# Probabilities sent through DRAM and turned by VectorE instead of being turned by TensorE

### Which function is being tuned?

```
q, k, v = split_heads(x @ Wq + bq), split_heads(x @ Wk + bk), split_heads(x @ Wv + bv)
scores  = q @ k^T / sqrt(64) + beta * adj
scores  = where(adj > 0, scores, -9e15)
out     = layernorm(x + merge_heads(softmax(scores) @ v))      # eps 1e-5, no gain or bias
```

### What does the change do?

The probabilities of a pair are written by four DMAs to a DRAM buffer, one for every 32 queries, and read back by a fifth so that each partition holds 32 by 32 blocks of the transpose. VectorE turns the blocks with one operation of 1024 elements a partition, behind the maxima and the sums of its stage. ScalarE rounds the high half from SBUF and GpSimd takes the low half, which was VectorE's. The scale of 2^15 goes into the exponent's bias as a lift of 3.99, by one more small ScalarE operation a half. The sums over keys come three stages behind the projections and follow the scores, in two banks in place of one. The work on x and the layer norm lies otherwise over the stages, and SyncE's DMAs are issued stage by stage.

```diff
...
     HIGHEST = 3e38
-    P_SCALE = 2.0 ** 15
+    P_LIFT = 3.99
     EXPONENT = 0x7F800000
     VS = HD + 2
     BANKS = 4
...
     V_TILES = [[(0, 0), (1, 0)], [(2, 0)], [(3, 0)], [(0, 1)], [(1, 1)], [(2, 1), (3, 1)]]
-    X_TURNS = [[], [], [0, 1], [2, 3], [4, 5], []]
-    X_CHUNKS = [[], [], [], [0, 1], [2, 3], [4, 5]]
+    X_TURNS = [[], [], [0, 1, 2], [3, 4], [5], []]
+    X_CHUNKS = [[], [], [], [0, 1, 2], [3, 4], [5]]
+    LN_GRAPHS = [[0, 1], [2, 3]]
     V_AT, Q_AT, K_AT = {}, [], []
     at = 0
     for hp in range(PAIRS):
...
+        probs = in_piece(0, 1024, 1024, F32, "p (j h g b) -> p j h g b", j=4, h=2, g=GB)
+        p_mixed = in_piece(0, 2048, 1024, F32, "p (j h g b) -> p j h g b", j=4, h=2, g=GB)
+        p_turned = in_piece(0, 3072, 1024, F32, "p (j h g b) -> p j h g b", j=4, h=2, g=GB)
+        p_moved = nc.dram_tensor("p_moved", [4, BLOCK, 4, 2 * GB * BLOCK], F32, kind="Internal").ap()
         y_odd = within(C, 4, F32, "p (g d) -> p g d", g=GB)
         xT_odd = within(C + 4, 4, F16, "p (e c r) -> p e c r", e=2, c=C)
...
+            def move_probs(i, hp):
+                wait_alone(sp, exp_ready, halves(i, hp, 1))
+                wait_alone(sp, p_loaded, i.count(PAIRS * 16, hp * 16))
+                for a in range(4):
+                    queries = slice(a * BLOCK, (a + 1) * BLOCK)
+                    sp.dma_start(p_moved[:, :, a, :].rearrange("j r n -> r j n"),
+                                 probs[queries, :, :, :, :].rearrange("p j h g b -> p j (h g b)"))\
+                      .then_inc(p_written, 16)
+                wait_alone(sp, p_is_turned, stages(i, hp) - 1)
+                wait_alone(sp, p_written, i.count(PAIRS * 64, hp * 64 + 64))
+                sp.dma_start(p_mixed.rearrange("p j h g b -> p (j h g b)"),
+                             p_moved.rearrange("j r a n -> (j r) (a n)")).then_inc(p_loaded, 16)
+            def stage(i, hp, first, last, far):
+                scored = stage_before(i, hp, 1, first)
+                if hp == PAIRS - 1 and not first:
+                    store_y(i.before())
+                if scored:
+                    move_probs(*scored)
+                if hp == 0 and not last:
+                    load_adj(i)
+                if hp == 4 and far and not last:
+                    load_next_x(i)
+                if hp == PAIRS - 1 and not last:
+                    load_y(i, first)
             def group(i, first=False, last=False, far=True):
-                if not last:
-                    load_adj(i)
-                if not first:
-                    store_y(i.before())
-                if far and not last:
-                    load_next_x(i)
...
                 sp.dma_start(x_in[:, g, :], x[g]).then_inc(x_first[g], 16)
             group(Group(GROUPS - 3, 0, 1))
             group(Group(GROUPS - 2, 0, 0), far=False)
             group(END, last=True)
+            move_probs(END, PAIRS - 1)
             for part in range(2):
                 sp.wait_ge(normed, GROUPS + part)
                 sp.dma_start(out_g[GROUPS - 1][:, 2 * part:2 * part + 2, :], y[1][:, 2 * part:2 * part + 2, :])\
...
+                pool.tensor_tensor(lo, p_turned[:, :, half, :, :], hi, ALU.subtract).then_inc(pT_split, 1)
             def group(i, first=False, last=False):
                 for hp in range(PAIRS):
-                    summed = stage_before(i, hp, 2, first)
+                    turned, summed = (stage_before(i, hp, n, first) for n in (2, 3))
+                    if 1 <= hp < 3:
+                        fill_y(i, range(2 * hp - 2, 2 * hp))
+                    qk_rest(i, hp, 0)
                     if summed:
-                        add_to_y(*summed, 0)
-                    qk_rest(i, hp, 0)
+                        for half in range(2):
+                            add_to_y(*summed, half)
+                    if turned:
+                        for half in range(2):
+                            pT_rest(*turned, half)
                     qk_rest(i, hp, 1)
-                    if summed:
-                        add_to_y(*summed, 1)
-                    if hp < 2:
-                        fill_y(i, range(2 * hp, 2 * hp + 2))
             pool.memset(ident[:, :], 0.0).then_inc(ident_zeroed, 1)
             pool.wait_ge(ident_zeroed, 1)
...
-            def transpose_probs(i, hp, half):
-                pe.wait_ge(exp_ready, halves(i, hp, half))
-                since(pe, pT_split, halves(i, hp, half) - 1)
-                for g in range(GB):
-                    done = pe.transpose(pT_ps[:, g * N:(g + 1) * N], probs[:, half, g, :], ident[:, :])
-                done.then_inc(pT_ready, 1)
             def spread_x(i):
                 pe.wait_ge(x_step, i.count(X_STEPS, 7))
...
                 pe.wait_ge(pT_split, halves(i, hp, half))
-                since(pe, attn_scaled, halves(i, hp, half) - 1)
+                since(pe, attn_scaled, halves(i, hp, half) - 2)
                 if hp % (PAIRS // 2) == 0 and half == 0:
                     pe.wait_ge(proj_free, tiles(i, V_AT[(GB - 1, 2 * hp // PAIRS)]))
-                if spread:
-                    spread_x(i.next())
                 h = 2 * hp + half
                 for g in range(GB):
-                    to = attn_ps[:, g * VS:g * VS + HD + 1]
+                    to = attn_ps[half][:, g * VS:g * VS + HD + 1]
                     p_hi, p_lo = pT_hi[:, half, g, :], pT_lo[:, half, g, :]
                     pe.matmul(to, p_hi, v_hi[:, g, h, 0:HD + 1], start=True, stop=False)
                     pe.matmul(to[:, 0:HD], p_hi, v_lo[:, g, h, :], start=False, stop=False)
...
             def stage(i, hp, first, last):
-                scored, summed = (stage_before(i, hp, n, first) for n in (1, 2))
+                scored, summed = (stage_before(i, hp, n, first) for n in (1, 3))
                 if hp == 0:
                     if first:
                         pe.wait_ge(proj_free, FIRST_TILES)
                     project_v(i, tile, first)
                 if hp == 1 and first:
                     pe.wait_ge(w_step, OTHERS_SCALED - 3)
-                    pe.matmul(attn_ps[:, :2 * P], ones_b[:, :], diag[:, 0:2, :].rearrange("p a b -> p (a b)"),
+                    pe.matmul(attn_ps[0][:, :2 * P], ones_b[:, :], diag[:, 0:2, :].rearrange("p a b -> p (a b)"),
                               start=True, stop=True).then_inc(w_spread, 1)
-                if summed:
-                    transpose_probs(*summed, 0)
                 project(i, hp, 0, first)
-                if summed:
-                    attend(*summed, 0, spread=hp == 2 and not last)
-                    transpose_probs(*summed, 1)
                 if scored:
                     scores(*scored)
+                if hp == 2 and not last:
+                    spread_x(i.next())
+                if summed:
+                    attend(*summed, 0)
+                    attend(*summed, 1)
                 project(i, hp, 1, first)
-                if summed:
-                    attend(*summed, 1)
             def group(i, first=False, last=False):
                 for hp in range(PAIRS):
...
             def exps(i, hp, half):
                 act.wait_ge(negmax_ready, halves(i, hp, half))
+                act.activation(lifted[:, half * GB:(half + 1) * GB], negmax[:, half * GB:(half + 1) * GB], ACT.Identity,
+                               bias=lift[:, 0:1]).then_inc(max_lifted, 1)
+                act.wait_ge(max_lifted, halves(i, hp, half))
                 for g in range(GB):
                     at = half * GB + g
-                    done = act.activation(probs[:, half, g, :], probs[:, half, g, :], ACT.Exp,
-                                          bias=negmax[:, at:at + 1], scale=-1.0)
+                    done = act.activation(probs[:, :, half, g, :], probs[:, :, half, g, :], ACT.Exp,
+                                          bias=lifted[:, at:at + 1], scale=-1.0)
                 done.then_inc(exp_ready, 1)
             def pT_hi_of(i, hp, half):
-                act.wait_ge(pT_ready, halves(i, hp, half))
-                act.activation(pT_hi[:, half, :, :], pT_ps[:, :].rearrange("p (g n) -> p g n", n=N),
-                               ACT.Copy, scale=P_SCALE).then_inc(pT_rounded, 1)
+                if half == 0:
+                    act.wait_ge(p_is_turned, stages(i, hp))
+                since(act, attn_ready, halves(i, hp, half) - 2)
+                act.activation(pT_hi[:, half, :, :].rearrange("p g (j b) -> p j g b", b=BLOCK),
+                               p_turned[:, :, half, :, :], ACT.Copy).then_inc(pT_rounded, 1)
             def stds(i, graphs, part):
                 act.wait_ge(var_ready, i.count(1, part + 1))
...
             def stage(i, hp, first, last):
-                scored, summed = (stage_before(i, hp, n, first) for n in (1, 2))
+                scored, turned = (stage_before(i, hp, n, first) for n in (1, 2))
                 for tile in V_TILES[hp]:
                     v_rounded(i, tile)
```

(155 more changed lines are left out.)

1 line of the change is left out of this document (removed).

### What does the profiler show before the change?

How to read it: one execution, slowest core, us unless ns; L and a number is a source line. 1 busy time by engine, 2 the same in 40 slices (tenths; PEclk the granted TensorE clock), 3 DMA queues, 4 the chain that set the end, 5 groups by cost and what they waited for, 6 DMA issues and landing times.

```text
span 2794.7 us, 62634 instructions
## 1 busy us (share of the span) xinstructions
PE 2739.2 (98%) x22331; PEld 1571.5 (56%) x22331; DVE 2116.6 (76%) x6655; ACT 1274.9 (46%) x2869; POOL 985.1 (35%) x911
## 2 busy tenths in 40 slices
PE   5999999999999999999999999999999999999997
PEld 2555555555555555555555555555555555555554
DVE  7777777777777777777777777777777777777765
ACT  2544444444444444444444444444444444444434
POOL 1333333333333333333333333333333333333332
PEclk7999999999999999999999999999999999999998
DMA  6211222202222112222022221122221122220211
GB/s 182 49 32 43 73 73 73 56 24 67 73 73 73 37 37 72 73 73 69 25 54 73 73 73 44 30 73 72 73 69 32 46 73 73 73 47 27 73 47 46
DMA packets 444930, 170.83 MB, mean 61 GB/s; under 512 B 384928, under 2 KB 410528, under 8 KB 444640
## 3 DMA queue, kind: packets, MB, share of 16 engines
q1 hardware_dynamic: 444464, 166.48, 23.8%
q0 software_dynamic: 176, 0.40, 0.1%
HBM read 116.53 MB, written 50.33 MB: 60 GB/s over the span
## 4 chain that ended last, share of the span: by engine, by line
PE 97%; DVE 2%; ACT 0%; issue 0%; DMA 0%; POOL 0%; SPq 0%; POOLq 0%; DVEq 0%; ACTq 0%
PE proj_ps L477 18%; PE proj_ps L478 18%; PE proj_ps L479 18%; PE proj_ps L496 9%; PE proj_ps L495 9%; PE proj_ps L497 9%; PE pT_ps L525 6%; PE score_ps L510 5%; PE attn_ps L545 2%; PE attn_ps L547 2%; PE attn_ps L546 2%; DVE w_max L722 0%; DVE w_lo L727 0%; DMA x_in<-in_x_dram 0%; DVE v_max L722 0%
## 5 line engine op out<-in xcount | busy, mean ns | idle before, releaser
L654 ACT ACTIVATE w_raw<-w_raw,negmax 128x128 f32<-128x128 f32 x1536 | 490.5, 390 | 261.0 <-DVE negmax L927 256.9
L660 ACT ACTIVATE w_raw<-pT_ps 128x512 f16<-128x512 f32 x384 | 228.9, 596 | 671.1 <-PE pT_ps L525 671.1
L419 POOL TENSOR_TENSOR k_lo<-qk,k_hi 128x512 f16<-128x512 f32 x192 | 246.2, 1282 | 722.4 <-ACT k_hi L621 722.4
L927 DVE CUSTOM_DVE_ANT_0 w_raw<-score_ps,mask,s_back 128x128 f32<-128x128 f32 x1536 | 445.9, 347 | 36.9 <-PE score_ps L510 33.8
L477 PE MATMUL proj_ps<-xT_even,w_hi 128*128 128x512 f16 x1152 | 439.1, 381 | 6.3 <-DVE w_lo L727 6.3
L478 PE MATMUL proj_ps<-xT_even,w_hi 128*128 128x512 f16 x1152 | 438.0, 380 | 0.0
L479 PE MATMUL proj_ps<-xT_even,w_lo 128*128 128x512 f16 x1152 | 437.8, 380 | 0.0
L477 PE MATMUL proj_ps<-w_raw,w_hi 128*128 128x512 f16 x1152 | 437.6, 380 | 0.0
L478 PE MATMUL proj_ps<-w_raw,w_hi 128*128 128x512 f16 x1152 | 436.6, 379 | 0.0
L479 PE MATMUL proj_ps<-w_raw,w_lo 128*128 128x512 f16 x1152 | 436.6, 379 | 0.0
L910 DVE SCALAR_TENSOR_TENSOR v_lo<-proj_ps,v_hi 128x384 f16<-128x384 f32 x256 | 142.7, 558 | 295.7 <-ACT v_hi L628 295.1
(11 more groups left out here) (119 smaller groups left out, 5484.0 us busy)
## 6 DMA issues: line engine op xcount, KB each, us to landing
x_in<-in_x_dram SPq DMA_DIRECT2D x128, 384.0 KB, 6.8
y_even<-in_x_dram SPq DMA_DIRECT2D x16, 1536.0 KB, 8.2
w_raw<-in_x_dram SPq DMA_DIRECT2D x16, 1536.0 KB, 9.0
out_dram<-y_even SPq DMA_DIRECT2D x16, 1536.0 KB, 6.0
out_dram<-w_raw SPq DMA_DIRECT2D x15, 1536.0 KB, 6.0
adj_in<-in_adj_dram SPq DMA_DIRECT2D x32, 256.0 KB, 2.8
w_raw<-in_L_gnn_Wv_dram SPq DMA_DIRECT2D x6, 384.0 KB, 9.6
w_raw<-in_L_gnn_Wq_dram SPq DMA_DIRECT2D x6, 384.0 KB, 7.7
```

The lines of the kernel that those rows point to most:

```text
L419: pool.tensor_tensor(lo[:, hp % 2, :], qk32[:, is_k, :], hi[:, hp % 2, :], ALU.subtract).then_inc(qk_ready, 1)
L654: done = act.activation(probs[:, half, g, :], probs[:, half, g, :], ACT.Exp, bias=negmax[:, at:at + 1], scale=-1.0)
L660: act.activation(pT_hi[:, half, :, :], pT_ps[:, :].rearrange("p (g n) -> p g n", n=N), ACT.Copy, scale=P_SCALE).then_inc(pT_rounded, 1)
L927: done = dve.tensor_tensor_reduce(probs[:, half, g, :], score_ps[half][:, rows], mask[:, i.parity, g, :], s_back[:, i.parity:i.parity + 1] ...
```

### What were the times without the change?

| | before |
|---|---|
| time, median of 3 runs | 2796.76 us (2796.25 to 2796.81) |
| profiled execution, its own time | 2796.52 us |
| its span in the trace | 2794.7 us |
| TensorE matmul busy | 2739.2 us (98%) |
| VectorE busy | 2116.6 us (76%) |
| ScalarE busy | 1274.9 us (46%) |
| GpSimd busy | 985.1 us (35%) |
| mean granted TensorE clock | 0.99 |
| large DMA queue, share of 16 engines | 23.8%, 166.48 MB |
| one load of x blocks, 384 KB, issue to landing | 6.8 us |
| one store of a group's output, 1536 KB, issue to landing | 6.0 us |
| one load of adj, 256 KB, issue to landing | 2.8 us |

### What happened to the run time?

Change in run time: -3.9%.

The kernel takes 2687.59 us (median of 4 runs, 2686.31 to 2689.01) where the kernel before takes 2796.78 us: a ratio of 0.961 (0.9593 to 0.9627), 109 us less. TensorE is busy 169 us less, and idle 59 us more.

What follows compares the result with a forecast made beforehand. The prediction took TensorE to bound the kernel: 2797 - 195 (transposes removed) + 30 (queue delay) + 12 (end) = about 2644 us, taken as 2638 us for delay possibly hidden, between 2600 and 2710 us.

Steps and rivals of the forecast that it cites:

- That TensorE bounded the kernel and the work would come off the path: The chain that ended last runs almost wholly through TensorE; moving the probabilities' turn off it frees 170 to 210 us.
- What the removal is worth, 195 us: TensorE's turns of the probabilities: 384 quartets at about 0.45 to 0.55 us leave the path, 195 us in the sum.
- That no other engine becomes the bound by its sum: VectorE's load stays near 2115 us of about 2600; GpSimd gains 450 us on 985; ScalarE gains a small operation per half.
- That a pair's write and read back take 8 to 9 us of about 13 us: In most stages, 512 KB each way takes 8 to 9 us of about 13 between last exponential and turn.
- That the key half of the next scores, queued behind the turned probabilities on three engines, would come late to TensorE: One stage in six: key half, queued behind the turn on VectorE, ScalarE and GpSimd; maxima and turn 4 to 5 us late.
- That the burst of x loads on SyncE's queue would be what makes it late, 1 us a group, 30 us in all: One stage in six, next x holds SyncE's queue 10.73 us before the probabilities' write; 1 us reaches TensorE, about 30 us altogether.
- The prediction's worst case: Delay behind x loads reaches TensorE whole, over 7 us a group, ending at about 2820 us; chance of slower 0.10.
- The end, 12 us longer: At the kernel's end the last write, read, turn and split run in series, adding about 12 us.
- 6 us what was taken off the sum for delay that might be hidden: The sum of about 2644 us was taken as 2638 us, as part of the queue's delay may be hidden.

### Why was the prediction nearly right, and where its terms were off?

The main cause of the measured 109 us: the float32 transposes of the probabilities left TensorE, which was busy without a gap. TensorE's busy time fell by 169 us (2739.2 to 2569.8 us), and leaving out three quarters of the transposes in the kernel before, with nothing else changed, took 122 us off it. 59 us were given back as new idle time of TensorE: 47 us within the groups, of which 45 us fall at one place of each group, 8 us at the end and 4 us at the start.

- **That TensorE bounded the kernel and the work would come off the path.** Right. With one in four transposes kept and nothing else changed the kernel took 2674.9 us, and TensorE was still busy without a gap.
- **What the removal is worth, 195 us.** Mis-sized. It took 0.51 us for four transposes, from 0.45 to 0.55 us read in one pair's queue; the measured value is 0.43 us, 0.108 us each and 166 us in all, and the busy time says 169 us. This is the larger half of the miss; the 6% that the transposes held of the chain that ended last (about 170 us), which the prediction had before it, was the better reading.
- **That no other engine becomes the bound by its sum.** Right: VectorE 77%, ScalarE 51%, GpSimd 51% busy. But sums say nothing of one stage, and one stage was too full.
- **That a pair's write and read back take 8 to 9 us of about 13 us.** About right: in a usual stage the read lands some 7 us behind the last exponential, and the turn starts 12 us behind it.
- **That the key half of the next scores, queued behind the turned probabilities on three engines, would come late to TensorE.** The mechanism was right. With the key's rounding and low half put ahead of the probabilities' on ScalarE and GpSimd, TensorE's wait for it fell from 46.3 to 2.5 us and the kernel took 2657.9 us.
- **That the burst of x loads on SyncE's queue would be what makes it late, 1 us a group, 30 us in all.** This step failed. The delay exists: in one group's timeline the write behind the burst is issued 5.6 us behind its last exponential, where 0.2 us is usual, and VectorE waited 23.7 us in all for such writes. Under 2 us of it reached TensorE: with the x transfers cut to 16 KB a group VectorE's wait was gone, TensorE's wait for the key was still 44.8 of 46.3 us, and the kernel was not faster (2698.4 us). The key was late in another stage, three stages ahead, and by 1.3 to 1.7 us a group. There VectorE's turns of x and statistics, ScalarE's table load and square root, and the turned probabilities all stand ahead of it. With the table load and square root alone put behind the key, the wait at this place fell by 1.0 us; what the turns of x and the statistics add was not tested. The burst is a second bound just behind: in that kernel 18.4 us of waiting came from it (33.2 us with the burst, 14.8 us without), and the time fell by 12 us where 32 were expected. That 30 us were forecast and 47 us came is luck, as they are two different waits. The prediction's worst case, over 7 us a group from the burst, did not come near.
- **The end, 12 us longer.** 8 us by the idle time behind 2640 us; the start took 4 us more, which was not counted.

The measured terms give 2797 - 169 + 47 + 8 + 4 = 2687 us. The forecast of 2638 us, with 2600 to 2710 us around it, held the time, 26 us of the difference being the removal, 17 us the stall and 6 us what was taken off the sum for delay that might be hidden; start and end together come to the 12 us that the sum had for the end alone.

On the square root: the Trainium skill ("ScalarE: Activation LUTs", What ACT_TABLE_LOAD costs) gives about 1283 ns for a table load, the same for every set. The trace agrees, 1.28 us. The same section adds a drain of about 1380 ns to each switch of sets; the trace shows none here, as the exponentials end at 1405.14 us, the load runs from 1405.15 to 1406.43 us and the square root starts at 1406.45 us. About 1.05 us of the load and square root lay on the key's path, since the turn ended at about 1405.6 us and ScalarE took up the turned probabilities at 1406.65 us. With the two moved behind the key, the stall went from 1.31 and 1.67 us to about 0.31 and 0.67 us in alternate groups.

### What carries over to other kernels?

When work is moved off the bounding engine, read the freed time from its share of the chain that ended last, or from start to start over the whole row of instructions, and not from their durations, which overlap: four transposes of 0.27 us each held TensorE for 0.43 us. Then go through the stages one by one and follow the operand that the bounding engine needs next through the queue of each helper engine: here 3.4 us of work on the turned probabilities stood ahead of the key on ScalarE and GpSimd, while both were half idle. And a reordering is worth less than the wait that it ends: with the key first its wait fell by 44 us and the time by 30 us, since 10 us came back as waits for the operands that now came last. With the table load and square root moved away, the next bound took back 18 of the 32 us expected.

### What did the runs show of the hardware?

- TensorE lost time inside a row of v projections with nothing in the profile to release it, 14 times for 12.4 us when the x loads were cut, and 14 times for 28.3 us with the square root moved as well; with the square root moved and the x loads whole it was 4 times for 1.2 us, and in the changed kernel and in both kernels with the key first it did not show. There are 15 iterations of a loop of two groups. The Trainium skill ("Runtime: NRT & Kernel Launch", Instruction fetch mechanics) says that an engine's instructions are fetched by DMA block by block and that a taken branch can stall for its target. No run here shows that this is the cause. Some of the gaps fall together with the issue of the four probability writes behind the x loads: with the square root moved and the x loads cut, one gap lies from 1267.5 to 1270.0 us and the issue from 1267.1 to 1269.7 us. It stays open.
- VectorE's layer norm operation of 768 elements took 1.08 us on average before (1093 and 1068 ns for the two buffers) and 0.79 us after (799 and 787 ns), with the same shape. In the timeline before, two of them took 2.10 us at 1390.37 us while GpSimd's key product took 1.55 us for its usual 1.16 us; after, two took 1.26 us at 1424.68 us with GpSimd idle. The Trainium skill ("SBUF — State Buffer", two separate sides) says that VectorE and GpSimd share a pair of ports as an exclusive lock, held for an instruction. The trace agrees in that both slow down when they meet; the pair's 2.10 us is less than the 2.42 us of the three one after the other. No run here moved the two apart with nothing else changed.
- A DMA on SyncE's queue took longer to issue behind the burst of small pieces: the four probability writes took 4.74 us there and 1.75 us in most other stages, and with the x loads cut to 16 KB about 2.2 us at the same place; the store of the output between them took 2.10 us to issue, and 0.42 us with the x loads cut.
